# An eight-block network on one core: the fourth attention's loads of K and Q, and both mixtures' router scores and last stores, rearranged

### Which function is being tuned?

```python
def _L0_ffn_ref(x, gate_w, w1, b1, w2, b2, shared...):      # 8 experts, top 2, all experts computed
    logits = xf @ gate_w                                    # (1024, 256) @ (256, 8)
    top_logits, top_idx = jax.lax.top_k(logits, 2)
    gates = ...softmax(top_logits) put back on the chosen experts...
    h = gelu(jnp.einsum('nd,edh->neh', xf, w1) + b1)
    routed = jnp.einsum('ne,ned->nd', gates, jnp.einsum('neh,ehd->ned', h, w2) + b2)
    return routed + gelu(xf @ shared_w1 + shared_b1) @ shared_w2 + shared_b2

def _L3_xattn_ref(x, cond, Wq, bq, Wkv, bkv, Wp, bp):       # 16 heads of 16 features, 1024 x 1024 scores
    q, k, v = ...projections, by heads, each rounded to whole numbers times a scale...
    attn = jax.nn.softmax(jnp.einsum('bhqd,bhkd->bhqk', q, k), axis=-1)
    attn = _fq_unsigned(attn, axis=-1)                      # rounded to 0..255 times a scale
    return merged_heads(jnp.einsum('bhqk,bhkd->bhqd', attn, v)) @ Wp + bp

def _L3_ffn_ref(hidden_states, router_w, w1, w2, w_gate, w_up, w_down):   # 8 experts, top 2, hidden 512
    top_logits, top_indices = jax.lax.top_k(x @ router_w, 2)
    scores = jax.nn.softmax(top_logits, axis=-1)
    # each token's row goes to its two experts: silu(g) * u @ w2[e], weighted by scores
    shared = jax.nn.silu(x @ w_gate) * (x @ w_up) @ w_down
    return combined + shared
```

### What does the change do?

In the fourth attention the K of two heads comes with one DMA, and Q goes to DRAM once (`q16`) and comes back, repeated three times by the access pattern, with one DMA for each head; only heads 0 and 1 still get Q from SBUF. The rows of K and Q are ordered feature by feature instead of part by part. K of the next pair is loaded at the even head's first unit, Q at its third. In both mixtures the router's weights are padded to 32 columns and are the stationary operand, four token quarters side by side in the columns of the array; the result is copied out, turned back by two transposes and copied again. In the last mixture the last two blocks' results are stored by SyncE's queue instead of ScalarE's, the last block's down product comes one unit earlier, the merges are spread over four units, the output is stored in four DMAs instead of eight, and the first block's transpose stands ahead of the last shared product.

```diff
+LANES, WIDE = 4, 32
+def score_experts(pe, core, GW, bank):
+    for c in range(NC):
+        for j in range(LANES):
+            ins = pe.matmul(core.PS[WIDE * j:WIDE * (j + 1), bank, 0:TOK // LANES], GW[:, c, :],
+                            core.XT[:, c, j * TOK // LANES:(j + 1) * TOK // LANES],
+                            start=(c == 0), stop=(c == NC - 1))
+    return ins
+def turn_scores(pe, core, LW, bank):
+    for i in range(NT // LANES):
+        ins = pe.transpose(core.PS[:, bank, TOK // LANES + i * P:TOK // LANES + (i + 1) * P],
+                           LW[:, i * P:(i + 1) * P], core.identf[:, :])
+    return ins
...
@@ moe_gelu: PE, DVE
-            for t in range(NT):
-                for c in range(NC):
-                    ins = pe.matmul(core.PS[:, 7, t * E:(t + 1) * E], core.XT[:, c, t * P:(t + 1) * P],
-                                    GW[:, c, :], start=(c == 0), stop=(c == NC - 1))
-            ins.then_inc(logits, 1)
+            score_experts(pe, core, GW, 7).then_inc(logits, 1)
...
+                if u == 0:
+                    pe.wait_ge(lifted, 1)
+                    turn_scores(pe, core, LW, 7).then_inc(l_turned, 1)
...
-            dve.tensor_copy(L[:, :, :], core.PS[:, 7, 0:NT * E].rearrange("p (t e) -> p t e", e=E)).then_inc(taken, 1)
+            dve.tensor_copy(LW[:, :], core.PS[:, 7, 0:TOK // LANES]).then_inc(lifted, 1)
+            dve.wait_ge(l_turned, 1)
+            dve.tensor_copy(L[:, :, :].rearrange("p (j i) e -> p i j e", j=LANES), turned_scores(core, 7)
+                            ).then_inc(taken, 1)
@@ route (last mixture): PE; DVE as above
+        score_experts(pe, core, GW, bank).then_inc(logits, 1)
+        pe.wait_ge(lifted, 1)
+        turn_scores(pe, core, LW, bank).then_inc(l_turned, 1)
@@ moe_silu: SP
+            for b in range(BLOCKS - LATE, BLOCKS):
+                sp.wait_ge(y_out, b + 1)
+                sp.dma_start(ys[b * P:(b + 1) * P, :], YB[:, b % YRING, :]).then_inc(y_stored[b % YRING], 16)
+            for pair in range(NT // 2):
...
+                sp.dma_start(out[2 * pair * P:2 * (pair + 1) * P, :].rearrange("(t p) d -> p t d", p=P),
+                             core.X[:, 2 * pair:2 * pair + 2, :]).then_inc(core.out_stored, 16)
@@ moe_silu: PE
+                if n == SC + BLOCKS + 1:
+                    go_down(BLOCKS - 1)
                 if n < NU:
                     go_up(n)
...
                 if n == SC - 1:
+                    turn_x(0)
                     shared_part(n)
-                    turn_x(0)
                     turn_x(1)
...
-                if 2 <= n and units[n - 2][0] == "block":
+                if 2 <= n and units[n - 2][0] == "block" and units[n - 2][2] < BLOCKS - 1:
                     go_down(units[n - 2][2])
@@ moe_silu: DVE
-                if n == NU - 2:
+                if NU - 5 <= n < NU - 1:
                     dve.wait_ge(x_added, 2)
-                    for t in range(4):
-                        merge(t)
-                if n == NU - 1:
-                    for t in range(4, NT):
+                    for t in (2 * (n - NU + 5), 2 * (n - NU + 5) + 1):
                         merge(t)
@@ ffn_relu2: where K of the fourth attention is stored
-                        sp.dma_start(k16[8 * c:8 * c + 8, 16 * i:16 * i + 16, :],
+                        sp.dma_start(k16[8 * c:8 * c + 8, :, i, :],
@@ attention_l3: SP
-                def load(h):
-                    sp.wait_ge(scored, NT * (h - RING + 1))
-                    load_k(h)
-                    load_q(h, slice(0, TOK), q_in[h % RING])
+                def load_k(pair):
+                    sp.dma_start(slots(K, pair), ks[2 * pair:2 * pair + 2].rearrange("h d i t -> (d i) h t")
+                                 ).then_inc(k_in[pair % PAIRS], 16)
+                def load_q(pair):
+                    for n in range(2):
+                        sp.dma_start(slots(Q, pair)[:, n, :],
+                                     qs[2 * pair + n].unsqueeze(1).to_broadcast([HD, PARTS, TOK])
+                                     ).then_inc(q_in[pair % PAIRS], 16)
+                def send_q(h, tokens, done):
                     for i in range(PARTS):
+                        sp.dma_start(Q[i:ROWS:PARTS, h, tokens], QT[HD * h:HD * (h + 1), 0, tokens]
+                                     ).then_inc(done, 16)
+                def store_q(c):
+                    sp.dma_start(qs[8 * c:8 * c + 8].rearrange("h d t -> (h d) t"), QT[:, c, :]).then_inc(q_stored, 16)
...
                 sp.wait_ge(out_a, 3)
-                load_q(0, slice(HALF, TOK), q_late)
-                for h in range(1, RING):
-                    load_q(h, slice(0, TOK), q_in[h])
+                send_q(0, slice(HALF, TOK), q_late)
+                store_q(0)
+                send_q(1, slice(0, TOK), q_second)
                 sp.wait_ge(out_a, 4)
+                store_q(1)
                 for m in range(NU // 2):
...
-                    if t == 0 and h and h + RING - 1 < HEADS:
-                        load(h + RING - 1)
+                    if h == 0 and t == 2:
+                        sp.wait_ge(q_stored, 32)
+                        load_q(1)
+                    if t == 0 and h % 2 == 0 and h and h // 2 + 1 < HEADS // 2:
+                        load_k(h // 2 + 1)
+                    if t == 2 and h % 2 == 0 and h and h // 2 + 1 < HEADS // 2:
+                        load_q(h // 2 + 1)
```

More of the change, by code:

```diff
@@ L251, in layer_norm, with turned_scores @@
     core.release(old)
+LANES, WIDE = 4, 32
[11 more added lines that the diff above has]
+    return ins
+def turned_scores(core, bank):
+    return core.PS[:, bank, TOK // LANES:TOK // LANES + NT // LANES * P].rearrange(
+        "p (i j e) -> p i j e", j=LANES, e=WIDE)[:, :, :, 0:8]
 def out_project(core, Wo, bias_dram):
@@ L1037, in moe_gelu @@
     E, EX = 8, 10
-    logits, taken, vmax, diff, ex, gated, turned, turned_out, up, acted, down, added, biased, completed = (core.sem(n) for n in (
-        "logits", "taken", "vmax", "diff", "ex", "gated", "turned", "turned_out", "up", "acted", "down", "added",
+    logits, lifted, l_turned, taken, vmax, diff, ex, gated, turned, turned_out, up, acted, down, added, biased, completed = (core.sem(n) for n in (
+        "logits", "lifted", "l_turned", "taken", "vmax", "diff", "ex", "gated", "turned", "turned_out", "up", "acted", "down", "added",
         "biased", "completed"))
@@ L1043, in moe_gelu @@
     L = core.sb(ctx, "logit", [P, NT, E], F32)
+    LW = core.sb(ctx, "logit_rows", [P, TOK // LANES], F32)
     M8 = core.sb(ctx, "top", [P, NT, 8], F32)
@@ L1164, in route @@
     E, BLOCKS = 8, slots // P
-    logits, vmax, diff, ex, masked, counted, drawn, made, routed = (core.sem(n) for n in (
-        "logits", "vmax", "diff", "ex", "masked", "counted", "drawn", "made", "routed"))
+    logits, lifted, l_turned, vmax, diff, ex, masked, counted, drawn, made, routed = (core.sem(n) for n in (
+        "logits", "lifted", "l_turned", "vmax", "diff", "ex", "masked", "counted", "drawn", "made", "routed"))
     placed = core.sem("placed")
@@ L1229, in dve_choose @@
         dve.wait_ge(logits, 1)
-        chain(dve.tensor_copy(L[:, :, :], core.PS[:, bank, 0:NT * E].rearrange("p (t e) -> p t e", e=E)))
+        dve.tensor_copy(LW[:, :], core.PS[:, bank, 0:TOK // LANES]).then_inc(lifted, 1)
+        dve.wait_ge(l_turned, 1)
+        chain(dve.tensor_copy(L[:, :, :].rearrange("p (j i) e -> p i j e", j=LANES), turned_scores(core, bank)))
         for t in range(NT):
@@ L1297, in moe_silu @@
     SHARED_BANKS = ((6, 7), (6, 4))
-    XRING, YRING = 4, 3
+    XRING, YRING, LATE = 4, 3, 2
     XB = core.sb(ctx, "block_x", [P, XRING, D], F32)
@@ L1345, in _ @@
                 sp.dma_start(XB[:, b % XRING, :], xs[b * P:(b + 1) * P, :]).then_inc(x_in[b % XRING], 16)
-            for t in range(NT):
-                if t < NT // 2:
-                    sp.wait_ge(merged, 2 * (t + 1))
-                else:
-                    sp.wait_ge(x_added, t // 2 + 1)
-                sp.dma_start(out[t * P:(t + 1) * P, :], core.X[:, t, :]).then_inc(core.out_stored, 16)
-            sp.wait_ge(core.out_stored, 16 * NT)
+            for b in range(BLOCKS - LATE, BLOCKS):
+                sp.wait_ge(y_out, b + 1)
+                sp.dma_start(ys[b * P:(b + 1) * P, :], YB[:, b % YRING, :]).then_inc(y_stored[b % YRING], 16)
+            for pair in range(NT // 2):
+                if pair < NT // 4:
+                    sp.wait_ge(merged, 4 * (pair + 1))
+                else:
+                    sp.wait_ge(x_added, pair + 1)
+                sp.dma_start(out[2 * pair * P:2 * (pair + 1) * P, :].rearrange("(t p) d -> p t d", p=P),
+                             core.X[:, 2 * pair:2 * pair + 2, :]).then_inc(core.out_stored, 16)
+            sp.wait_ge(core.out_stored, 16 * NT // 2)
         @block.tensor
@@ L1470, in _ @@
                                    ).then_inc(h_out, 1)
-                if n >= 3 and units[n - 3][0] == "block":
```

(61 more changed lines are left out.)

### Where does the old version spend its time?

One profiled execution on the slowest core, in us unless ns is written; L12 is line 12 of the kernel. 1 busy time (PEld: TensorE's weight loads), 2 busy tenths in 40 slices (PEclk: granted clock), 3 DMA queues, 4 the chain that ended last, 5 costly groups with the idle time before them and its releaser, 6 DMA issues. The chain is left out here.

```text
span 1060.7 us, 15508 instructions
## 1 busy us (share of the span) xinstructions
PE 902.7 (85%) x5390; PEld 529.0 (50%) x5416; DVE 603.8 (57%) x1292; ACT 521.1 (49%) x797; POOL 257.1 (24%) x304
## 2 busy tenths in 40 slices
PE   5799997999899537889979877767777899999997
PEld 2344445666378415344436643333335555666664
DVE  3688745444435677635556688999995412112114
ACT  3277773212432584567854338998995212222210
POOL 4011100000000000315324236776784050000013
PEclk9699998899899668999989975887868799999999
DMA  3523301000369102476442527888874021111013
GB/s 109 157 63 84 110 18 46 0 1 1 119 72 64 30 0 76 132 185 150 84 146 98 111 74 151 159 157 197 196 155 83 1 99 35 42 49 45 20 40 99
DMA packets 130794, 91.64 MB, mean 86 GB/s; under 512 B 92889, under 2 KB 119811, under 8 KB 129011
## 3 DMA queue, kind: packets, MB, share of 16 engines
q1 hardware_dynamic: 125822, 83.42, 34.7%
q0 software_dynamic: 1536, 4.20, 1.2%
q10 hardware_dynamic: 3360, 3.04, 0.8%
HBM read 55.50 MB, written 15.86 MB: 67 GB/s over the span
## 5 line engine op out<-in xcount | busy, mean ns | idle before, releaser
L2432 DVE CUSTOM_DVE_ANT_0 sb_XT<-PS,sb_l_iq,sb_l_nsq 128x1024 f32<-128x1024 f32 x128 | 158.1, 1280 | 9.2 <-PE PS L2324 8.1
L2377 ACT ACTIVATE sb_l_E<-PS,sb_l_NB,sb_L3SQS 128x1024 uint8<-128x1024 f32 x128 | 154.4, 1207 | 13.9 <-DVE sb_l_NB L2432 12.8
L2268 POOL CAST sb_l_ET<-sb_l_EP 128x1024 bf16<-128x1024 uint8 x127 | 127.4, 1047 | 46.1 <-DMA sb_l_EP<-sb_l_E 45.4
L2324 PE MATMUL PS<-sb_l_K,sb_l_Q 128*128 128x512 bf16 x232 | 99.6, 515 | 30.2 <-ACT sb_l_E L2377 26.2
L630 DVE TENSOR_REDUCE sb_negmax<-PS 128x2 f32<-128x512 f32 x128 | 84.0, 689 | 17.5 <-PE PS L470 17.2
L2334 PEld LDWEIGHTS PS<-sb_L3VI,sb_l_ET 128*128 128x128 bf16 x1024 | 45.3, 104 | 79.3 <-POOL sb_l_ET L2268 58.5
L1385 PE MATMUL PS<-sb_L3w,sb_block_xT 128*128 x184 | 82.8, 593 | 0.7 <-issue 0.7
L618 ACT ACTIVATE sb_E<-PS 128x1024 f32<-128x1024 f32 x64 | 65.6, 1024 | 30.0 <-PE PS L533 29.9
L940 ACT ACTIVATE sb_E<-PS 128x1024 f32<-128x1024 f32 x64 | 65.5, 1024 | 23.1 <-PE PS L847 19.3
L863 POOL MEMSET sb_rms_eps<- 128x1 f32 x1 | 0.1, 98 | 281.4 <-POOLq L181 281.4
L1497 DVE TENSOR_TENSOR sb_hidden<-sb_hidden,PS 128x512 f32<-128x512 f32 x23 | 15.8, 688 | 84.7 <-ACT sb_hidden L1458 84.7
(11 more groups left out here) (358 smaller groups left out, 1731.0 us busy)
## 6 DMA issues: line engine op xcount, KB each, us to landing
sb_Q<-q SPq DMA_DIRECT2D x45, 192.0 KB
sb_L3w<-L3w SPq DMA_DIRECT2D x16, 512.0 KB, 5.5
sb_K<-k SPq DMA_DIRECT2D x24, 192.0 KB
sb_W2E<-L3w SPq DMA_DIRECT2D x8, 512.0 KB, 4.3
q<-sb_q_parts SPq DMA_DIRECT2D x12, 256.0 KB, 2.4
xs<-zero_row SPq DMA_DIRECT2D x1, 2944.0 KB, 48.8
sb_block_x<-xs SPq DMA_DIRECT2D x23, 128.0 KB, 2.2
ys<-sb_block_y ACTq DMA_DIRECT2D x23, 128.0 KB, 2.4
```

The lines of the kernel that those rows point to most:

```text
L2268: return eng.tensor_copy(ET[:, u % CRING], EP[:, u // 2 % TRING, :, :, u % 2])
L2324: ins = pe.matmul(core.bank(2 * (n % SRING) + half), Q[:, h % RING, t * P:(t + 1) * P], K[:, h % RING, half * HALF:(half + 1) * HALF], sta ...
L2377: act.activation(E[:, n // 2 % ERING, :, n % 2], S(n), ACT.Exp, bias=NB[:, n:n + 1], scale=of_unit(SQS, h, t), accum_out=ZS[:, n:n + 1]).t ...
L2432: dve.tensor_tensor_reduce(SPENT[:, n % 2, :], S(n), of_unit(OFF, h, t).to_broadcast([P, TOK]), of_unit(NSQ, h, t), 3.0e38, ALU.add, ALU.m ...
```

### How long did it take before?

| | |
|---|---|
| median of 3 executions | 1062.08 us (1056.22 to 1068.07) |
| profiled execution: own time, span | 1062.47 us, 1060.7 us |
| busy: PE, DVE, ACT, POOL | 902.7, 603.8, 521.1, 257.1 us |
| granted TensorE clock, mean | 0.895 |
| exponents of the fourth attention (L2377) | 128, the first starts at 634.0 us, the last at 804.3 |

### Did it help?

Run time went down by 1.4%.

The kernel with the change takes 1046.51 us (median of 4, 1040.9 to 1049.8) against 1061.53 us before (median of 4, 1056.22 to 1068.07), a ratio of 0.9856 with a 95% interval of 0.9819 to 0.9892. That is 15.0 us less, give or take 3.9. The profiled execution was the fastest of the four, 1040.9 us with a span of 1039.1 us, so the two traces differ by more than the medians do: 21.6 us.

The account below looks back on a forecast made before the run. It took VectorE to set the fourth attention and TensorE to bound the last mixture; 2.5 + 1.5 + 4.4 + 3.5 + 2 + 1 - 0.7 = 14.2 us less gave 1048 us, range 1038 to 1059.

Parts of the forecast that it names:

- The scores: Router scores, both mixtures: 128 x 32 stationary tiles overlap at 0.08 us a record, sixteen taking 1.3 us instead of 6.96.
- The prediction's step from there: Both mixtures: copies and transposes add about 1.6 us to VectorE's chain, so the choice comes some 4.3 us sooner.
- The first mixture gains less than the last: Scores: first mixture gains 3.5 us, its first activation waiting for the gates' exponent; last mixture, bound by TensorE, 4.4 us.
- The attention's start: Fourth attention, SyncE's queue: six of 12 Q copies stay, two stores join; first transposing DMA leaves about 2.5 us earlier.
- The rest of the attention's loop: Fourth attention: 1.5 us of VectorE's other idle time come back, as a head pair costs three issues instead of eight.
- The strongest way to the other side: Fourth attention: bursts of two heads' loads delay transposing DMAs some 3 us in seven pairs, 21 us; about 1073 us.
- the 9.2 us of slack: Fourth attention: VectorE's idle time beside 128 offsets that fill 158.1 us, set against the feared 21 us.
- The last mixture's order: Last mixture's reordering: 2 us gained at the end, 1 us by an earlier first transpose, 0.7 us lost at one bank.
- the earlier first transpose: Last mixture: an earlier first transpose gives 1 us.
- at the end: Last mixture: VectorE's merges, which run on after TensorE stops, leave the end, and 2 us go.
- the bank of down products: Last mixture: the wait for the single bank of down products costs 0.7 us.
- The gathers were to start 8 us sooner: Last mixture's end: an earlier last down product and store start the gathers, before at 1028.15 us, about 8 us sooner.

### Why was the prediction right in its sum, and where its terms missed?

**What the change gained, and by what.** The kernel went from 1061.5 to 1046.5 us, 11.5 to 19.2 us less by the interval, and the gain is the sum of three, of which the scores side by side in TensorE's columns are the largest. Each part of the change was run alone: the router's scores of both mixtures took the time to 0.9909 of before (0.9876 to 0.9942), the fourth attention's loads to 0.9944 (0.9917 to 0.9971), the reordering of the last mixture to 0.9966 (0.9945 to 0.9986). The medians fell by 8.4, 5.3 and 2.8 us, 16.5 in all. The product of the three ratios is 0.982, at the lower end of the interval of the whole, 0.9819 to 0.9892, so within the noise no part hides another.

**The scores: right in the mechanism, near in the size.** The prediction took the cost of side-by-side products from the first attention, whose 128 x 32 records overlap to 0.08 us each, and expected 1.3 us in place of 6.96. They take 1.07 us at full clock and 1.94 us at half, and the 6.96 us were measured at half clock too, so like with like they take 1.94 us in place of 6.96. The prediction's step from there holds a slip: 6.96 - 1.3 - 1.6 is 4.1 and not 4.3. Measured in the last mixture, the scores reach the choice of experts 3.8 us sooner (3.42 us after the first score record instead of 7.23), and TensorE's first product for the shared expert starts 2.95 us after it instead of 6.82.

That the columns side by side are what pays is shown, not argued. With the same stationary weights but all four token quarters in the same 32 columns the records take 3.61 us at full clock, the copy that follows 1.21 instead of 0.42 us, and the kernel is no faster than before (1.0033, interval 1.0014 to 1.0051). The Trainium skill's page TensorEngine Tiling (Array Packing), section Performance Considerations, names this form: a moving dimension of 32 is made the stationary one and tiled by four columns (here it is 8, padded to 32). The trace agrees with a gain of 3.61 / 1.07 = 3.4.

**The first mixture gains less than the last: right.** 3.5 us were expected for it, because ScalarE's exponent and its table come between the gates and the first activation. TensorE indeed waits 1.72 us there (kernel after, timeline):

```profile
187.56 1.99 PE L1093 MATMUL PS<-sb_L0w,sb_hidden 128*128 128x256 f32 x8 [1.72 <-ACT sb_hidden L1131]
```

The first pair of traces seemed to say 5.4 us, but the clock granted in the old scores was 0.50 in one execution and higher in the next, with records of 361 or 256 ns in identical code. With the score records at a like level the gain is 3.4 to 3.5 us. In the last mixture 4.4 us were expected, and the stage with the scores alone took 236.98 us against 240.9 to 242.3 without, 3.9 to 5.3 us; 3.9 of them are TensorE's earlier start on the shared expert, which is the same in every trace, and the rest varies with the clock.

**The attention's start: right.** The first transposing DMA was to leave 2.5 us earlier, and it leaves 3.39 instead of 6.08 us after the first exponent, 2.7 us. The pause that followed from it, 3.67 us between two exponents that otherwise follow in about 1.3, is gone. With Q of heads 2 and 3 moved behind the first transposing DMAs, and nothing else changed, the first pause is gone as well and the kernel takes 0.996 of before (0.9943 to 0.9978), though a part of the pause comes back six units later, where a transposing DMA leaves 2.9 us late.

**The rest of the attention's loop: mechanism right, size a little small.** The term was that 1.5 us of the other idle time of VectorE come back, since a pair of heads costs three issues instead of eight. In idle time that is what the first pair of traces shows: outside the first pause of 2.5 us it fell from 6.6 to 5.2 us. In the loop's length it is more. The 128 exponents start within 165.1 and 165.5 us in the two kernels with this part, against 170.3 us before, 5 us, of which 2.4 are the first pause, so 2.4 to 2.8. (The other kernels with the old loads, 169.7 to 172.1 us, put it at 1.8 to 4.6.) About 1 us of the difference is that offsets that do not wait overlap a little more: 128 of the same 1.28 us are busy for 157.0 instead of 158.1 us.

What sets it is how late the transposing DMAs leave behind other issues on SyncE's queue. Before it was one K and three Q in a row, 4 x 0.6 = 2.4 us, once a head, and behind the start transposing DMAs left up to 2.6 us after their exponents; now two Q stand in a row, 1.2 us, once a pair, and none leaves over 1.0 us late. With K by pairs but Q still sent by copies in SBUF, six in a row made transposing DMAs leave 2.7 to 3.9 us late in each pair, the loop took 178.1 us and the kernel was 0.7% slower than before (1.0073, interval 1.0045 to 1.0102). A plain DMA costs about 0.6 us of the queue whether it moves 32 KB within SBUF or 96 KB from DRAM, so the way over DRAM pays by turning three issues into one. The new order of the rows of K and Q is in all kernels with K by pairs and was not run by itself.

**The strongest way to the other side did not come.** It was that the loads of two heads in a burst hold back the transposing DMAs by some 3 us in each of seven pairs, 21 us in all, for about 1073 us. (That sum is 1062 + 21 - 10; the 9.2 us of slack that it names are not in it.) With the change the transposing DMAs landed after a median of 3.3 us against 3.5 us before, though K's DMA of 192 KB takes 3.5 us to land against 2.7 us for 96 KB. The mechanism is real, and the kernel with six copies in a row has it: held back by 2.7 to 3.9 us in each of seven pairs, its loop is 12.6 us longer than with two loads in their place, 1.8 us a pair and not 3. The same 192 KB a pair move either way, so it is the number of issues and not the bytes that drives it, and the change lowers that number.

**The last mixture's order: right in the sign of its terms, small by 1 us, and one step failed.** Expected were 1 us for the earlier first transpose, 2 us at the end and 0.7 us lost at the bank of down products; run alone the reordering gave 1.73, 2.55 and -0.86 us. The gathers were to start 8 us sooner relative to the end. They start 33.4 us before it instead of 32.6, and against the last products' start 1032.20 - 1005.68 = 26.5 instead of 23.0 us, 3.5 us. This step failed. The last block's result, before and after (timelines):

```profile
1022.14 0.42 DVE L1509 COPY sb_block_y<-PS 128x256 f32<-128x256 f32 x1 [2.14 <-PE PS L1407]
1025.58 0.33 ACTq L1474 DMA_DIRECT2D ys<-sb_block_y  x1
```

```profile
1002.67 0.42 DVE L1546 COPY sb_block_y<-PS 128x256 f32<-128x256 f32 x1
```

It was copied out at 1002.67 us, 4.7 us after its down product had ended (997.97), because in VectorE's program the copy comes after the product for the next shared unit, which started only at 1002.07 us. So the earlier down product brought the copy only 0.5 us nearer: it starts 29.5 us before the last products instead of 29.0. The other 3.0 us are the store's. On ScalarE's queue it waited from 1022.56 to 1025.58 us; on SyncE's it leaves at once. The miss cost nothing: with the merges spread over four units each pair of tiles was there when its turn came, the last by 2.0 us (landed at 1027.91, read at 1029.90). Whether the earlier down product, which costs 0.86 us, is worth its place was not run.

**The sum.** 14.2 us were forecast and 15.0 measured, give or take 3.9, so the closeness of the two sums is partly luck. The terms measured in the traces add up to 3.5 (first mixture) + 5.1 (attention's loop) + 4.3 (last mixture's scores) + 3.4 (its order) = 16.3 us, within that interval. The first two traces differ by 21.6 us. What they show beyond the terms lies in records that ran at another granted clock: 1.9 us in the fourth attention's first projection (9.01 against 7.14 us for the same 32 records, at 0.79 and 1.00), 2 us in the first mixture, 1 us in the last one's first two units (8.5 against 7.5 us; the same code took 7.1 to 9.9 us in the other traces).

### What carries over to other kernels?

The scores as products with 8 moving columns took a 128 x 128 stationary load for each of 32 records, 6.96 us at half clock. Make the narrow operand stationary and put four slices side by side in the columns: the scores then take 1.94 us at the same clock, and the turn back (one copy, two transposes, one small copy) adds about 1.2 us. Without the side by side the swap gained nothing here. On a queue that carries DMAs the pipeline waits for, count issues in a row ahead of them, not bytes, and look for the pause in the compute some units behind. Before you count on a result that comes earlier, look at what stands ahead of its reader in the reader's own program. Before you explain a difference of two traces, compare a stage that was not touched: here four untouched stages together differ by up to 7.8 us between executions.

### What did the runs show of the hardware?

The granted clock of TensorE over the old scores of the first mixture (16 products of 8 columns each, 32 records) was not a property of the code. In the window from 181 to 189 us it was 0.50 in the kernel before, at the 1.2 GHz level throughout; in another kernel with identical code up to there (Q of heads 2 and 3 sent late) the records shortened from 362 to 256 ns within the scores. Windows of the kernel before, then of the kernel after with its new scores (columns: stretch, length, busy time of PE, PEld, DVE, ACT, POOL, clock, DMA share, GB/s):

```profile
181.00:189.00 8.00, 7.23 (x33) 7.26 (x34) 0.69 (x2) 1.45 (x2) 0.00 (x0) 0.50 0.01 2
```

```profile
181.00:184.00 3.00, 3.00 (x23) 1.46 (x23) 0.42 (x1) 1.17 (x1) 0.00 (x0) 1.00 0.00 0
```

Sixteen overlapping score records took 1.07 us at full clock, 0.067 us a record where each one lasts 379 ns. A plain DMA issued on SyncE's queue in the fourth attention took about 0.6 us of that queue (0.57 for K, 7.46 / 12 for the copies of Q ahead of the first transposing DMA) and a transposing one at least 1.23 us; six copies in a row once took 4.82 us.
